# Hybrid conv-attention network on eight cores: the experts' first weights loaded at an earlier signal, the output bias split in four steps, and two pieces of rounding work moved from VectorE to ScalarE

## The chip, the cores and the metric

The kernel runs on all 8 cores of one Trainium2 chip. Each core gets all eight images, with its own one first, and all weights, and hands back its own image. The metric is the device time of the slowest core in microseconds. The kernel before takes 549.38 us (median of 3 runs, 549.04 to 549.95).

## The reference

Six layers, each added to the residual stream: a gated wavelet convolution, an attention with relative positions over eight images, a dynamic-convolution attention, an 8-bit quantised feed-forward layer, a causal attention and a mixture of experts. The last two need only the core's own image. The change lies in the fourth layer and reaches the fifth:

```
h   = einsum('bnc,hc->bnh', xq, fq_weight(w1_smoothed)) + b1
h   = gelu(h)                                   # 192 -> 768 channels
hq  = fq_act_sym(h)      # scale = max|h| / 127, round, clip; over all tokens
out = einsum('bnh,ch->bnc', hq, fq_weight(w2)) + b2
out = fq_act_asym(out)   # needs the min and max of the whole output
...
qkv = layernorm(t) @ w_attn + b_attn            # causal attention of one image
...
out = sum over e of comb[:, e] * (gelu(xt @ w1_e) @ w2_e)    # 16 experts
```

## The kernel before

The program is written by hand, engine by engine, in one block: what an engine does, and in which order, is the order of its code, and the engines meet on semaphores. SyncE (SP) issues nearly all DMAs, in order, each behind its waits.

**The hidden layer.** There are 2048 tokens, in four blocks (`nb`) of 512, and 768 hidden channels, in six tiles (`j`) of 128. The products go through Gelu on ScalarE (ACT, L1852) into `hid`, and VectorE (DVE) takes the largest magnitude of each (L2504). `f_w1q` counts three pairs of quantised weight tiles (L2482 to L2484); the last pair comes early in the hidden layer.

**Quantising it.** When the largest value of all is known, DVE makes the scale and its reciprocal, `f(42)` and `f(43)` (L2530, L2531), which raises `f_hs` to 3. Each of the 24 tiles (512 tokens by 128 channels) is then rounded by a multiply and the addition of a large constant, and afterwards clipped or shifted into `hq` in bf16. Who rounds which channel tile: j = 0 and 1 ACT (L1871), which also makes their `hq` (L1875); j = 3, 4, 5 GpSimd (POOL, L958); j = 2, called `SHARED`, DVE itself for blocks 0 and 1 (L2537, `round_shared`) and ACT for blocks 2 and 3. DVE makes `hq` of j = 2 to 5 (L2547, `quantise_hidden`). `f_hround` counts ACT's roundings, and `act_firsts(nb)` says how many came before block nb.

**The output of the layer.** TensorE (PE) multiplies image by image: two halves of 128 tokens, each with six matmuls over j (L1409) and one more that adds the bias (L1412). The bias is divided by the scale and split into bf16 parts that add up to it: the rows from 0, from 64 and from 96 on of `f_bias` hold the first, second and third part (L2552 to L2557, `split_bias`, six DVE steps, each waiting for the one before). The first bias matmul waits for `f_hs` 4. DVE scales each output with `f_s2row` while it takes the maximum (L2562, `output_largest`, from `f_hs` 5 on; `f_s2row` is itself multiplied by the scale at L2577) and then takes the minimum (L2569). The final scale needs all eight images. DVE then quantises its own image's output and normalises it for the causal attention (up to L1980).

**The experts' first weights.** `L3_ffn_w1` (192 by 3072) is loaded into `m_raw` by three transfers (L750, L752), of 1536 KB, 768 KB and 768 KB. Before the change SP issues them once `f_hq_ready` is 16, that is when DVE has quantised every block. DVE splits these weights into two parts in four halves (`split_w1`: a bit mask at L2601, a subtraction at L2605), and ACT rounds each half (`round_w1`, L1885 and L1883). DVE does this right behind the norm of the causal attention. ACT has one half ahead of each pair of copies of queries and keys (L1893, L1895) from the projections on PE (L1425). DVE starts the masks of the causal attention (L2629) only when its four halves are done. The experts' second weights (L756) are loaded after that, behind `f_done`.

The loop that splits, with its waits:

```
dve.wait_ge(w1_raw, 16 * 3)
after(dve, w1_top, n)      # ACT has rounded half n - 1
after(dve, w1_low, n)      # DVE has subtracted half n - 1
```

Of the kernel before, what the change touches and what calls it, by code (L numbers as in the profile page):

```python
# [5 lines left out]
def conv_attn_hybrid_kernel(nc, A, out):  # L6
# [47 lines left out]
    with ctx:  # L54
# [274 lines left out]
        def act_firsts(nb):  # L329

            return 2 * nb + max(nb - 2, 0)

# [288 lines left out]
        def _(sp):  # L621
# [126 lines left out]

            sp.wait_ge(f_hq_ready, 4 * NBLK)
            sp.dma_start(m_raw[0], A["L3_ffn_w1"][0:P, :]).then_inc(w1_raw, 16)  # L750
# [223 lines left out]
        def _(pe):  # L974
# [428 lines left out]
            for b in range(NB):  # L1403
                pe.wait_ge(f_hq_ready, 4 * (b // 2 + 1))
                pe.wait_ge(f_hq_act, 2 * (b // 2 + 1))
                for st in range(2):
                    part = ps[:, b, st * C:(st + 1) * C]
                    for j in range(NJ):
                        nc.tensor.matmul(part, hq[:, j, b * S + st * P:b * S + (st + 1) * P], f_w2t[:, j, :], start=j == 0, stop=False)  # L1409
                    if b == 0:  # L1410
                        pe.wait_ge(f_hs, 4)
                    last = nc.tensor.matmul(part, f_spread, f_bias, start=False, stop=True)  # L1412
                last.then_inc(f_omm, 1)
# [153 lines left out]
        def _(act):  # L1567
# [299 lines left out]
            for nb in range(NBLK):  # L1867
                cols = slice(nb * BLK, (nb + 1) * BLK)
                first = (SHARED,) * (nb >= 2) + ACT_BOTH
                for j in first:  # L1870
                    nc.scalar.activation(hid[:, j, cols], hid[:, j, cols], ACT.Identity, bias=fs[:, 60:61],  # L1871
                                         scale=fs[:, 43:44]).then_inc(f_hround, 1)
                for n, j in enumerate(ACT_BOTH):
                    act.wait_ge(f_hround, act_firsts(nb) + len(first) - 1 + n)
                    nc.scalar.activation(hq[:, j, cols], hid[:, j, cols], ACT.Identity, bias=fs[:, 61:62]).then_inc(f_hq_act, 1)  # L1875
            load_table(ACT.Exp)

# [82 lines left out]
        def _(dve):  # L1960
# [572 lines left out]

            def round_shared(nb):

                cols = slice(nb * BLK, (nb + 1) * BLK)
                step(vec.tensor_scalar(hid[:, SHARED, cols], hid[:, SHARED, cols], f(43), MAGIC, ALU.mult, ALU.add))  # L2537

            def quantise_hidden(nb, js):

                cols = slice(nb * BLK, (nb + 1) * BLK)
                for j in js:
                    if j in POOL_FIRST:
                        dve.wait_ge(f_hround_pool, KC * NBLK // 2 + 3 * nb + POOL_FIRST.index(j) + 1)
                    elif nb >= 2:
                        dve.wait_ge(f_hround, act_firsts(nb) + 1)
                    vec.tensor_scalar(hq[:, j, cols], hid[:, j, cols], MAGIC + 127.0, MAGIC, ALU.min, ALU.subtract).then_inc(f_hq_ready, 1)  # L2547

            def split_bias():

                rest = f_w1s[:, 0, :]
                step(vec.tensor_scalar(f_b2row, f_b2row, f(43), None, ALU.mult))  # L2552
                step(vec.tensor_copy(f_bias, f_b2row))
                step(vec.tensor_tensor(rest[64:P, :], f_b2row[64:P, :], f_bias[64:P, :], ALU.subtract))
                step(vec.tensor_copy(f_bias[64:P, :], rest[64:P, :]))
                step(vec.tensor_tensor(rest[96:P, :], rest[96:P, :], f_bias[96:P, :], ALU.subtract))
                vec.tensor_copy(f_bias[96:P, :], rest[96:P, :]).then_inc(f_hs, 1)  # L2557

# [12 lines left out]

            round_shared(0)
            quantise_hidden(0, (2,))
            split_bias()
            quantise_hidden(0, (3, 4, 5))
            round_shared(1)
            vec.tensor_scalar(f_s2row, f_s2row, f(42), None, ALU.mult).then_inc(f_hs, 1)  # L2577
            quantise_hidden(1, (2, 3))
# [164 lines left out]
```

## Time and profile before

| | |
|---|---|
| median of 3 runs | 549.38 us (549.04 to 549.95) |
| the profiled execution's own time | 549.89 us |
| span of its slowest core, core 5 | 548.2 us |
| spans of the eight cores | 534.7 to 548.2 us |
| PE busy | 425.2 us, 78% |
| DVE busy | 377.7 us, 69% |
| ACT busy | 238.3 us, 43% |
| POOL busy | 162.6 us, 30% |
| chain that ended last | PE 43%, DVE 25%, SP's queue 8%, DMA 8%, POOL 5%, ACT 5% |

The span runs from the first to the last instruction of a core; the execution's own time is 1.7 us longer than the longest span. The busy shares are averages over the whole program. The change lies between about 408 and 475 us of core 5, so what counts is who waits for whom in that stretch. The "chain that ended last" follows the waits back from the last instruction.

### The profile page before, as it was taken

To read this page: it belongs to the slowest core of one execution; us is meant where nothing else is said; L and a number is where in the kernel's file an instruction comes from. 1 tells how busy PE (TensorE), PEld (TensorE's weight loads), DVE (VectorE), ACT (ScalarE), POOL (GpSimd) and SP (SyncE) were. 2 spreads that over 40 slices of the span, in tenths; PEclk is the share of its full clock that TensorE was granted. 3 is DMA by queue.
4 is the path that set the end of the run, shared out by engine and by line. 5 is a ranking of instruction groups with operands and counts; after the bars stand their busy time and mean duration, and the time that the engine had idled before them with its cause. 6 is when DMAs were issued, how large, how long until landed. Compare 5 with 4: busy or idle time off the path is not lost.

```text
span 548.2 us, 7539 instructions; the slowest of 8 cores (534.7 to 548.2 us)
## 1 busy us (share of the span) xinstructions
PE 425.2 (78%) x2545; PEld 313.1 (57%) x2545; DVE 377.7 (69%) x860; ACT 238.3 (43%) x491; POOL 162.6 (30%) x206
## 2 busy tenths in 40 slices
PE   3468799989778998899977799965456265675997
PEld 3343347369555766567755578954432262453896
DVE  4899637555776675776678797796588885942432
ACT  3455432152145557767853113222458721741331
POOL 5110114230106000554246974788210701000100
PEclk9669879788779798999997999989859596666799
DMA  5400005745686553450054745460000029200000
GB/s 132 102 3 1 0 0 174 236 126 177 211 246 188 146 132 87 99 126 2 17 154 149 224 153 179 156 193 26 1 0 1 0 82 246 77 1 0 1 2 16
DMA packets 36146, 52.97 MB, mean 97 GB/s; under 512 B 6374, under 2 KB 32060, under 8 KB 35084
## 3 DMA queue, kind: packets, MB, share of 16 engines
q1 hardware_dynamic: 34108, 48.95, 31.4%
q10 hardware_dynamic: 2000, 3.54, 2.1%
q8 instruction: 21, 0.34, 0.3%
q14 instruction: 17, 0.14, 0.1%
HBM read 37.42 MB, written 12.44 MB: 91 GB/s over the span
## 4 chain that ended last, share of the span: by engine, by line
PE 43%; DVE 25%; SPq 8%; DMA 8%; POOL 5%; issue 5%; ACT 5%; ACTq 0%; DVEq 0%; POOLq 0%
PE ps L1208 6%; PE ps L1283 4%; PE ps L1223 4%; PE ps L1551 3%; SPq L614 3%; DMA arena<-in_L_ffn_w_dram 3%; PE ps L1541 3%; PE ps L1266 3%; DVE arena L2504 2%; DMA q_slot<-nmx_rows 2%; PE ps L1306 2%; PE ps L1019 2%; PE ps L1049 2%; SPq L602 2%; SPq L626 2%
## 5 line engine op out<-in xcount | busy, mean ns | idle before, releaser
L2001 DVE TENSOR_REDUCE nmx<-ps 128x2 f32<-128x512 f32 x96 | 63.3, 678 | 31.5 <-PE ps L988 31.0
L1575 ACT ACTIVATE arena<-ps 128x512 f32<-128x512 f32 x96 | 56.1, 589 | 50.4 <-PE ps L1006 49.8
L988 PE MATMUL ps<-k_slot,q_slot 112*128 112x256 f32 x192 | 47.1, 336 | 3.2 <-ACT arena L1711 2.3
L1006 PE MATMUL ps<-q_slot,k_slot 114*128 114x256 f32 x192 | 45.7, 325 | 4.5 <-DMA q_slot<-nmx_rows 3.6
L988 PEld LDWEIGHTS ps<-k_slot,q_slot 112*128 112x128 f32 x192 | 33.7, 215 | 12.2 <-issue 4.6
L888 POOL TENSOR_TENSOR arena<-arena 96x256 f32<-96x256 f32 x30 | 22.7, 791 | 55.3 <-ACT arena L1756 55.3
L1006 PEld LDWEIGHTS ps<-q_slot,k_slot 114*128 114x128 f32 x192 | 32.4, 208 | 10.6 <-ACT arena L1575 5.0
L1208 PE MATMUL ps<-arena,wqkv 96*96 96x512 f32 x64 | 35.8, 718 | 2.1 <-ACT arena L1646 2.1
L2365 DVE TENSOR_TENSOR arena<-arena 128x1728 f32<-128x1728 f32 x16 | 32.6, 2052 | 0.2 <-DMA arena<-v_rows 0.2
L1019 PE MATMUL ps<-arena 128*17 128x256 f32 x384 | 26.6, 396 | 0.0
L1756 ACT ACTIVATE arena<-arena,dw_sb 96x256 f32<-96x256 f32 x60 | 26.6, 496 | 0.0
L2708 DVE SCALAR_TENSOR_TENSOR res<-ps,arena,res 128x192 f32<-128x192 f32 x32 | 11.9, 413 | 20.5 <-PE ps L1551 20.5
L1319 PE MATMUL ps<-arena,ident 128*128 128x192 f32 x108 | 21.9, 364 | 5.3 <-DVE arena L2365 5.1
L1223 PE MATMUL ps<-arena,rel_bd 96*96 96x128 f32 x128 | 23.0, 353 | 2.5 <-DVE arena L2254 2.5
L1283 PE MATMUL ps<-arena 96*96 96x256 f32 x108 | 24.3, 378 | 0.0
L1319 PEld LDWEIGHTS ps<-arena,ident 128*128 128x128 f32 x108 | 20.4, 216 | 6.1 <-DVE arena L2365 6.0
L813 POOL TENSOR_TENSOR gsm<-gsm,negh 96x8 f32<-96x8 f32 x4 | 7.0, 1741 | 56.4 <-DVE gsm L2110 56.4
L1223 PEld LDWEIGHTS ps<-arena,rel_bd 96*96 96x96 f32 x128 | 20.0, 186 | 6.5 <-issue 4.2
L1208 PEld LDWEIGHTS ps<-arena,wqkv 96*96 96x96 f32 x64 | 11.9, 193 | 20.5 <-issue 19.9
L860 POOL TENSOR_TENSOR rstd<-veps,negh 128x2 f32<-128x2 f32 x2 | 1.4, 700 | 64.4 <-DVE veps L1974 64.4
L1283 PEld LDWEIGHTS ps<-arena 96*96 96x96 f32 x108 | 17.4, 162 | 5.1
L1551 PE MATMUL ps<-arena 128*128 128x192 f32 x96 | 19.6, 341 | 0.7 <-DVE res L2708 0.6
(359 smaller groups left out, 1057.6 us busy)
## 6 DMA issues: line engine op xcount, KB each, us to landing
arena<-v_rows SPq DMA_DIRECT2D x16, 864.0 KB, 6.6
q_slot<-scr_q_top SPq DMA_DIRECT2D x12, 192.0 KB, 4.4
k_slot<-scr_k_top SPq DMA_DIRECT2D x12, 192.0 KB, 3.8
arena<-in_L_ffn_w_dram SPq DMA_DIRECT2D x1, 2304.0 KB, 16.0
q_slot<-arena SPq DMA_DIRECT2D x18, 96.0 KB, 2.9
res<-in_x_dram SPq DMA_DIRECT2D x4, 384.0 KB, 6.4
v_rows<-arena SPq DMA_DIRECT2D x8, 192.0 KB, 2.2
arena<-in_L_ffn_w_dram SPq DMA_DIRECT2D x1, 1536.0 KB, 9.8
```

The costliest lines, as they stand in the source:

```text
L988: last = nc.tensor.matmul(ps[:, SCORE_BANKS[j % 3], st * S:(st + 1) * S], q[0:-2, st * P:(st + 1) * P], k[0:-2, :], start=True, stop=True)
L1006: last = nc.tensor.matmul(ps[:, 2 + i % 2, tt * S:(tt + 1) * S], k[:, tt * P:(tt + 1) * P], q[:, :], start=True, stop=True)
L1019: last = nc.tensor.matmul(ps[32 * n:32 * n + V1_WIDE, 4, 0:S], values(i // NH, tt, i % NH), probs[:, i % 8, tt * S:(tt + 1) * S], start=tt ...
L1208: last = nc.tensor.matmul(ps[0:CH, bank, :], wqkv[0:CH, k, at:at + CH], xn[0:CH, k, n * BLK:(n + 1) * BLK], start=k == 0, stop=k == KC - 1)
L1223: last = nc.tensor.matmul(o, rel_bd[:, int(what == "rw"), i:i + IMG, :].rearrange("p k n -> p (k n)"), rhs, start=True, stop=True)
L1283: last = nc.tensor.matmul(ps[0:CH, CONV_BANK[b], kc * S:(kc + 1) * S], merged_all[:, kc, k, :], qpad[0:CH, kc, b, k:k + S], start=k == 0, ...
L1319: nc.tensor.matmul(bank, ident[:, :], windows[half % 4][:, k, :], start=k == 0, stop=False)
L1551: last = nc.tensor.matmul(ps[:, 4 + e % 2, t * C:(t + 1) * C], m_hb[:, m % 4, t * P:(t + 1) * P], m_w2[:, m, :], start=m == ch[0], stop=m ...
L1575: nc.scalar.activation(probs[:, i % 8, :], ps[:, 2 + i % 2, :], ACT.Exp).then_inc(a.p_ready, 1)
L1756: last = nc.scalar.activation(taps[:, kc, n, :], qpad[0:CH, kc, b, n:n + S], ACT.Identity, scale=dw_sb[:, kc, n:n + 1])
L2001: vec.tensor_reduce(mine, ps[:, SCORE_BANKS[j % 3], :].rearrange("p (t s) -> p t s", s=S), AX, ALU.max, negate=True).then_inc(a.mx_ready, 1)
L2365: vec.tensor_tensor(by_head, by_head, kern[:, half, :, :].rearrange("p h k -> p k h").unsqueeze(3).to_broadcast([P, KW, NH, D]), ALU.mult) ...
```

## The change

It does three things.

1. SP issues the three loads of the experts' first weights when `f_w1q` is 3 and no longer when `f_hq_ready` is 16.
2. `split_bias` has four steps in place of six (the multiplication by `f(43)` is part of the steps and writes bf16 at once, and the last subtraction writes bf16 itself). It stands behind all four quantisations of the first block, where it stood behind the first of them.
3. ACT rounds tile j = 2 for blocks 0 and 1 too, so `round_shared` is gone from DVE. ACT, not DVE, multiplies `f_s2row` by the scale, behind its part of the first block. The first bias matmul waits for `f_hs` 5.

```
         def act_firsts(nb):
-            return 2 * nb + max(nb - 2, 0)
+            return 3 * nb
...
-            sp.wait_ge(f_hq_ready, 4 * NBLK)
+            sp.wait_ge(f_w1q, 3)
             sp.dma_start(m_raw[0], A["L3_ffn_w1"][0:P, :]).then_inc(w1_raw, 16)
...
                     if b == 0:
-                        pe.wait_ge(f_hs, 4)
+                        pe.wait_ge(f_hs, 5)
...
-                first = (SHARED,) * (nb >= 2) + ACT_BOTH
+                first = (SHARED, *ACT_BOTH)
...
+                if nb == 0:
+                    nc.scalar.activation(f_s2row, f_s2row, ACT.Copy, scale=fs[:, 42:43]).then_inc(f_hs, 1)
             load_table(ACT.Exp)
...
-            def round_shared(nb):
-
-                cols = slice(nb * BLK, (nb + 1) * BLK)
-                step(vec.tensor_scalar(hid[:, SHARED, cols], hid[:, SHARED, cols], f(43), MAGIC, ALU.mult, ALU.add))
-
             def quantise_hidden(nb, js):
...
-                    elif nb >= 2:
+                    else:
                         dve.wait_ge(f_hround, act_firsts(nb) + 1)
...
             def split_bias():
                 rest = f_w1s[:, 0, :]
-                step(vec.tensor_scalar(f_b2row, f_b2row, f(43), None, ALU.mult))
-                step(vec.tensor_copy(f_bias, f_b2row))
-                step(vec.tensor_tensor(rest[64:P, :], f_b2row[64:P, :], f_bias[64:P, :], ALU.subtract))
+                step(vec.tensor_scalar(f_bias, f_b2row, f(43), None, ALU.mult))
+                step(vec.scalar_tensor_tensor(out=rest[64:P, :], in0=f_b2row[64:P, :], scalar=fs[64:P, 43:44], in1=f_bias[64:P, :],
+                                              op0=ALU.mult, op1=ALU.subtract))
                 step(vec.tensor_copy(f_bias[64:P, :], rest[64:P, :]))
-                step(vec.tensor_tensor(rest[96:P, :], rest[96:P, :], f_bias[96:P, :], ALU.subtract))
-                vec.tensor_copy(f_bias[96:P, :], rest[96:P, :]).then_inc(f_hs, 1)
+                vec.tensor_tensor(f_bias[96:P, :], rest[96:P, :], f_bias[96:P, :], ALU.subtract).then_inc(f_hs, 1)
...
-            round_shared(0)
-            quantise_hidden(0, (2,))
+            quantise_hidden(0, (2, 3, 4, 5))
             split_bias()
-            quantise_hidden(0, (3, 4, 5))
-            round_shared(1)
-            vec.tensor_scalar(f_s2row, f_s2row, f(42), None, ALU.mult).then_inc(f_hs, 1)
             quantise_hidden(1, (2, 3))
```

DVE from the scale to the first output, in the kernel before. The names are tiles (nearly all of them parts of one tensor, `arena`), the figures partitions by columns, and the last figure of a row a repeat:

```order
L2537 TENSOR_SCALAR arena<-arena 128x512
L2547 TENSOR_SCALAR arena<-arena 128x512
L2552 TENSOR_SCALAR arena<-arena 128x192
L2553 CAST arena<-arena 128x192
L2554 TENSOR_TENSOR arena<-arena 64x192
L2555 CAST arena<-arena 64x192
L2556 TENSOR_TENSOR arena<-arena 32x192
L2557 CAST arena<-arena 32x192
L2547 TENSOR_SCALAR arena<-arena 128x512 x3
L2537 TENSOR_SCALAR arena<-arena 128x512
L2577 TENSOR_SCALAR arena<-arena 128x192
L2547 TENSOR_SCALAR arena<-arena 128x512 x2
```

The same stretch of DVE in the changed kernel, where L2544 is the quantisation and L2549 to L2553 split the bias:

```order
L2544 TENSOR_SCALAR arena<-arena 128x512 x4
L2549 TENSOR_SCALAR arena<-arena 128x192
L2550 SCALAR_TENSOR_TENSOR arena<-arena 64x192
L2552 CAST arena<-arena 64x192
L2553 TENSOR_TENSOR arena<-arena 32x192
L2544 TENSOR_SCALAR arena<-arena 128x512 x2
```

The four quantisations of block 0 stand together ahead of the bias; two roundings (L2537), two bias steps and the step on `f_s2row` (L2577) are gone.

ACT from the last Gelu on, with the difference marked:

```order
 L1852 ACTIVATE arena<-ps,arena 128x512 x2
-L1871 ACTIVATE arena<-arena 128x512 x2
+L1871 ACTIVATE arena<-arena 128x512 x3
 L1875 ACTIVATE arena<-arena 128x512 x2
-L1871 ACTIVATE arena<-arena 128x512 x2
+L1877 ACTIVATE arena<-arena 128x192
+L1871 ACTIVATE arena<-arena 128x512 x3
 L1875 ACTIVATE arena<-arena 128x512 x2
```

Blocks 0 and 1 have one rounding more each, and L1877 (`f_s2row`) lies between them.

SP's last issues ahead of the output, with what they wait for:

```order
 L724 DMA arena<-v_rows 128x1728 [waits sp_added]
-L750 DMA arena<-in_L_ffn_w_dram 128x3072 [waits f_hq_ready]
+L750 DMA arena<-in_L_ffn_w_dram 128x3072 [waits f_w1q]
 L752 DMA arena<-in_L_ffn_w_dram 64x3072 x2
 L756 DMA arena<-in_L_ffn_w_dram 128x24x192 [waits f_done]
```

The order of the issues is the same; only the signal in front of L750 is another. L724 is the last window of the dynamic convolution, which is done before the feed-forward layer begins.

## Rows read from the trace of the kernel before

**Rows 1.** Spans and granted clock of cores 3 and 5
```profile
core 3: 547.8 us, clock 0.844
core 5: 548.2 us, clock 0.851
```

**Rows 2.** Timeline, DVE, core 5: start, length, line, operation, count [idle before <-releaser]
```profile
407.23 1.00 DVE L2482 TENSOR_SCALAR arena<-arena 128x192 f32<-128x192 f32 x4
...
429.23 0.74 DVE L2552 TENSOR_SCALAR arena<-arena 128x192 f32<-128x192 f32 x1
...
433.53 1.89 DVE L2547 TENSOR_SCALAR arena<-arena 128x512 bf16<-128x512 f32 x3
...
436.84 1.16 DVE L2547 TENSOR_SCALAR arena<-arena 128x512 bf16<-128x512 f32 x2
...
440.04 0.56 DVE L2562 CUSTOM_DVE_ANT_1 arena<-ps,arena 128x384 f32<-128x384 f32 x1 [0.75 <-PE ps L1412]
```

**Rows 3.** Timeline, ACT and POOL, core 5, the same stretch
```profile
427.98 1.52 ACT L1871 ACTIVATE arena<-arena 128x512 f32<-128x512 f32 x2 [4.81 <-DVE arena L2531]
428.04 9.68 POOL L958 TENSOR_SCALAR arena<-arena 128x512 f32<-128x512 f32 x12 [16.94 <-DVE arena L2531]
429.41 1.32 ACT L1875 ACTIVATE arena<-arena 128x512 bf16<-128x512 f32 x2
...
433.26 2.21 ACT L1871 ACTIVATE arena<-arena 128x512 f32<-128x512 f32 x3
```

**Rows 4.** Timeline, PE, core 5: output blocks of the feed-forward layer
```profile
435.48 1.14 PE L1409 MATMUL ps<-arena 128*128 128x192 bf16 x6 [7.92 <-DVE arena L2547]
436.41 0.37 PE L1412 MATMUL ps<-arena 128*128 128x192 bf16 x1
...
446.62 0.67 PE L1409 MATMUL ps<-arena 128*128 128x192 bf16 x6 [0.73 <-DVE arena L2547]
```

**Rows 5.** Chain that ended last, core 5: start, length, what
```profile
447.54 16.03 DMA arena<-in_L_ffn_w_dram
```

**Rows 6.** Timeline, core 5: norm, projections and weight split of the causal attention
```profile
457.52 0.81 DVE L1980 TENSOR_SCALAR useg<-res,mv,rstd 128x192 f32<-128x192 f32 x2 [0.82 <-POOL rstd L860]
459.52 0.59 ACT L1623 ACTIVATE arena<-ps 96x512 f32<-96x512 f32 x1 [17.96 <-PE ps L1088]
460.16 7.07 PE L1425 MATMUL ps<-arena,wqk 96*16 96x256 f32 x96 [0.68 <-ACT arena L1623]
463.59 0.96 DVE L2601 TENSOR_SCALAR arena<-arena 128x1536 int32<-128x1536 int32 x1 [5.25 <-DMA arena<-in_L_ffn_w_dram]
464.58 1.48 ACT L1885 ACTIVATE mw_top<-arena 128x1536 fp32r<-128x1536 f32 x1 [4.47 <-DVE arena L2601]
464.59 1.76 DVE L2605 TENSOR_TENSOR mw_low<-arena 128x1536 fp32r<-128x1536 f32 x1
...
472.25 0.96 DVE L2601 TENSOR_SCALAR arena<-arena 128x1536 int32<-128x1536 int32 x1
...
475.03 0.30 DVE L2629 CUSTOM_DVE_ANT_0 ps<-ps,causal 128x128 f32<-128x128 f32 x1
```

**Rows 7.** Timeline, core 3, the same stage
```profile
463.14 8.47 PE L1425 MATMUL ps<-arena,wqk 96*16 96x256 f32 x96 [0.68 <-ACT arena L1623]
...
464.93 0.96 DVE L2601 TENSOR_SCALAR arena<-arena 128x1536 int32<-128x1536 int32 x1 [3.62 <-DMA arena<-in_L_ffn_w_dram]
...
476.38 0.30 DVE L2629 CUSTOM_DVE_ANT_0 ps<-ps,causal 128x128 f32<-128x128 f32 x1
```

**Rows 8.** Stretches, core 5: PE, PEld, DVE, ACT, POOL busy, PEclk, DMA share, GB/s
```profile
464.00:466.00 2.00, 2.00 (x44) 0.97 (x40) 1.97 (x2) 1.42 (x2) 0.00 (x0) 1.00 1.10 327
438.00:440.00 2.00, 2.00 (x16) 1.90 (x14) 1.24 (x4) 2.00 (x4) 0.00 (x0) 0.57 0.00 0
472.00:474.00 2.00, 1.57 (x12) 0.93 (x12) 1.83 (x3) 1.13 (x3) 0.00 (x0) 0.50 0.00 0
476.00:494.00 18.00, 13.88 (x94) 10.04 (x95) 10.84 (x54) 9.75 (x29) 0.00 (x0) 0.59 0.01 1
```

## The prediction
> **What bounds the kernel now.** I read four views in this order: the spans of all cores, the chain that ended last, the timelines of the engines between 405 and 480 us, and the same timelines on the other cores. Two cores matter for the metric: core 5 with the longest span and core 3, 0.4 us behind it [rows 1]. In the chain of core 5 one piece stands out: a transfer of the experts' first weights, 16.03 us long, from 447.54 to 463.57 [rows 5]. DVE had finished the norm at 458.33 (457.52 + 0.81) and then sat idle for 5.25 us until that transfer had landed [rows 6]. On core 3 the same idle time is 3.62 us [rows 7]. Behind it stand the four halves of `split_w1` and, behind those in DVE's order, the masks of the causal attention, at 475.03 on core 5 and 476.38 on core 3 [rows 6, 7]. So this is a true wait on the path.
>
> Earlier, from 428 to 440 us, the path is DVE's. The bias split runs from 429.23 to 433.53, where the other three quantisations of block 0 follow. PE, idle for 7.92 us, starts its first output block only at 435.48 [rows 2, 4]. DVE takes its second output at 440.04, after 0.75 us of waiting for PE [rows 2].
>
> **Part 1: VectorE, ScalarE and the bias (items 2 and 3).** All engines start at 427.98, where ACT begins [rows 3]. ACT now rounds tile 2 first, at 0.76 us a piece (1.52 / 2), so DVE can start its first quantisation at about 428.78. While POOL is busy (428.04 to 437.72) a quantisation takes 0.63 us (1.89 / 3) [rows 2, 3]. Four of them end at about 431.35; POOL's three tiles come every 0.81 us (9.68 / 12) from 428.85 on and hold up none. The six bias steps took 4.30 us (433.53 - 429.23), 0.72 each [rows 2]. The new `scalar_tensor_tensor` does not occur in this form; between 0.63 (a quantisation) and 1.1 (that and half of it again, as it reads two tensors) I take 0.74, the length of the first bias step, to which it is nearest in size. So four steps cost about 2.9 us and end at 434.3. The first bias matmul starts at 434.35, not 436.41 [rows 4]: **2.05 us earlier**. Its new partner in the wait, `f_s2row` on ACT, is ready long before: three roundings (2.21) and two conversions (1.32) at a pitch of 3.34 from 427.98 end at 431.3, and a step on 128x192 costs less than the 0.66 of a conversion on 128x512 [rows 3].
>
> PE does its first six matmuls from 431.4 on, so the wait lies in front of the bias, with the rest of block 0 and the three following halves behind it in PE's queue. From the bias matmul to DVE's second output it took 3.63 us (440.04 - 436.41) [rows 2, 4]. The new one comes at 437.98 if that stays. DVE gets there in time: 434.3, two quantisations (1.16), one output (0.64 with the accumulator read, an estimate from the 0.56 of the row), two more quantisations (1.16, as POOL is still busy) make 437.3. From there DVE's work per image is unchanged, so the 2.05 us carry on to the norm. I take off 0.15 for PE's clock. In 438 to 440 us it was granted 0.57, so it rose from the lower level (1.2 GHz) to the upper only near 439.7, after PE had been at work since 435.48 [rows 4, 8]; if it rises no sooner now, the third image, ready for DVE at 439.6 by DVE's own pace, is late by up to 0.5. Part 1: **-1.9 us**, between -2.1 and -1.3.
>
> What ACT pays is hidden: two more roundings of 0.76 and the step on `f_s2row`, up to 2.2 us in all; its four blocks ended at about 440.05 (433.26 + 2 x 3.4) and now end by 442.2. PE needs that block only for images 6 and 7, from 446.6 on, and there it waits for DVE's last quantisations [rows 4], which will come at about 444.7. That cover is 2.5 us; were it gone, ACT's delay would show one for one. The table load behind it has 16 us of idle time.
>
> The Trainium skill speaks against some of this. Rows first: inside POOL's run a quantisation takes 0.63 us, and POOL's operations 0.81 [rows 2, 3]. The Trainium skill (SBUF, "SBUF: two separate sides") says that such DVE operations and GpSimd share a port pair as an exclusive lock, the second one blocked for the whole instruction of the first. By it, eight DVE operations in a row would each sit out one of POOL's and cost far more than the 5.5 us of my sum. The measured 1.89 us for three say that it does not go that far; I keep the rows and make this rival A.
>
> **Part 2: the transfer (item 1).** SP's queue is empty from the last window on, so the load starts when the last weight pair is quantised, at 408.23 (407.23 + 1.00) [rows 2]. With the 17 us that it took it lands near 425.5, some 31 us before anyone needs it. The same DVE and ACT operations took as long with a DMA share of 1.10 as with 0.00: the mask step took 0.96 both at 463.59 and at 472.25 [rows 6, 8]. So I cost the transfer's new place at nothing.
>
> The gain is not the 5.25 us, since ACT is next. I take the start of the projections, L1425 (460.16 before, 458.26 now), as zero. DVE's norm ends at -1.83, so the first mask step runs -1.8 to -0.83 and its subtraction to 0.97. ACT ends the norm copy at -0.05 and rounds the first half until 1.43 (1.48). The second mask step waits for that round: 1.45 to 2.4, subtraction to 4.2. ACT, however, has the first queries and keys in between. PE gives the keys at 3.4 (L1425 needs 1.7 for each of six groups at 1.2 GHz, and 0.85 at 2.4; 7.07 is about two groups slow and four fast) [rows 6]. So ACT rounds half 2 from 3.8 to 5.25, and DVE's third mask step starts at 5.27, subtraction to 8.0. ACT rounds half 3 until 7.75, DVE's fourth half runs 8.05 to 10.8. The first attention mask then starts at **10.85**, where it was 14.87 on core 5 (475.03 - 460.16): **-4.0 us**. On core 3 it was 13.24: **-2.4 us** [rows 7]. Where the projections take 8.47 us as on core 3, the keys of the second group come at 6.8, and the start slips to 11.4. The scores are hardly late: the value projections, by an estimate as long as two groups of L1425 at the upper clock (1.7), and twelve score matmuls, 1.6 even at the lower clock [rows 8], end by 7.07 + 3.3 = 10.4, and the first head's by 9.5. I take the middle, 11.1: -3.7 on core 5 and -2.1 on core 3.
>
> **Sum.** Core 5: -1.9 - 3.7 = -5.6, a span of 542.6. Core 3: -1.9 - 2.1 = -4.0, a span of 543.8. Core 3 becomes the slowest, because its transfer was the less late. The profiled execution would take 549.89 - 548.2 + 543.8 = 545.5. It lies 0.5 above the median of 549.38, so the forecast is **545.0 us**, 4.4 us or 0.8% faster.
>
> **Rivals.**
> A. *Part 1 gives nothing*: VectorE loses each meeting with GpSimd: each operation takes one of POOL's, 0.81, and its own, 0.25 for 128x192 without POOL (1.00 / 4) [rows 2, 3], 1.1 with a gap; eight of them end the bias at 428.8 + 8.8 = 437.6, and its matmul comes 1.2 us later than before (437.65 against 436.41). The rule above would bring this. For it: the lengthened steps. Against: 0.63 us each in the rows. It gives 545.0 + 1.9 + 1.2 = 548.1; with half of the meetings lost 546.5. Chance 0.08.
> B. *The clock stays up*: with projections, scores and turns closer together PE may keep the upper clock. It had 0.50 in 472 to 474 us and 0.59 on the mean of 476 to 494, with PE busy for 13.9 us [rows 8]. At the full clock that work takes 13.9 x 0.59 = 8.2 us, 5.7 less; at most half of it can be on the path, as ACT's exponents and DVE's masks alternate with it (10.8 and 9.8 us busy). So up to 2.5 us more: 542.5. Against: gaps of some 2 us stay in PE's work, while scores wait for the masks. Chance 0.13.
> C. *Slower*: the transfer, now under the hidden layer (408 to 425 us), slows Gelu and maxima there, which are on the path. 16 us of them lie under it, so a slowdown of 27% eats the 4.4 us, and above that the kernel is slower; at 35% it takes 550.6. Against: the equal lengths of 0.96 with and without traffic. Chance 0.03.
> D. *The load does not move*: SP is held by something else, and only part 1 is left: 549.4 - 1.9 = 547.5. Against: the issue order, which puts nothing between. Chance 0.02.
> The forecast has 0.70, and 0.04 is left for what I do not see.
>
> **Range and chances.** The bounds of part 1 (0.8), the spread of part 2 between 10.85 and 11.4 and which core is last (core 5 at 542.6 in its span, core 3 at 543.8, or one that had waited less) give 543.6 to 546.5. With B in full and half of A the range is 542.5 to 547.3. A change of 0.2% (1.1 us, 548.3) is about what can be told from none: faster 0.92, within 0.2% 0.04, slower 0.04.
>
> **What would show it.** DVE's idle time before the first mask step is gone, and its four mask steps stand some 3.2, 3.8 and 2.8 us apart, held by ACT and PE. The first bias matmul stands 6.6 us behind the scale (8.6 before). The masks start near 41.5 us behind the scale on every core (47.25 on core 5 and 45.1 on core 3 before). The hidden layer's maxima keep their length. Wrong would be: POOL in front of the first quantisations, PE waiting for ACT's `hq` at image 6, or longer Gelus.

## The result, and the profile after

| | before | after |
|---|---|---|
| median, same chip, four runs each | 549.66 us (549.04 to 556.74) | 542.99 us (542.68 to 543.6) |
| ratio of the two | | 0.9895 [0.986, 0.993] |
| the profiled execution's own time | 549.89 us | 542.68 us |
| span of its slowest core | 548.2 us, core 5 | 541.0 us, core 0 |
| spans of the eight cores | 534.7 to 548.2 us | 533.7 to 541.0 us |

The changed kernel is 6.7 us faster by the medians and 1.05% by the ratio, which leaves out executions in which part of the chip was in its slower state. The forecast was 545.0 with a range of 542.5 to 547.3: the sign and the range held, and the gain is 2.3 us larger than its 4.4. Two later comparisons of the same two kernels gave 5.9 and 5.5 us by the medians, so about 1 us of the 6.7 is scatter between comparisons.

First the spans of the profiled execution of after. Core 3, which the prediction saw as the last, is in the middle:

```profile
core 0: 541.0 us, clock 0.852
core 1: 537.7 us, clock 0.848
...
core 3: 535.8 us, clock 0.850
...
core 5: 535.2 us, clock 0.844
```

The timeline of core 0 around the quantisation, with DVE, PE, POOL and ACT together (start, length, engine, line, operation, count, idle before and releaser). L2533 is the reciprocal of the scale:

```profile
427.23 0.16 DVE L2533 RECIPROCAL arena<-arena 128x1 f32<-128x1 f32 x1
427.49 9.89 POOL L958 TENSOR_SCALAR arena<-arena 128x512 f32<-128x512 f32 x12 [16.94 <-DVE arena L2533]
428.35 2.19 DVE L2544 TENSOR_SCALAR arena<-arena 128x512 bf16<-128x512 f32 x4 [0.95 <-ACT arena L1871]
430.46 0.67 DVE L2549 TENSOR_SCALAR arena<-arena 128x192 bf16<-128x192 f32 x1
430.79 0.44 ACT L1877 ACTIVATE arena<-arena 128x192 f32<-128x192 f32 x1
431.16 0.72 DVE L2550 SCALAR_TENSOR_TENSOR arena<-arena 64x192 f32<-64x192 f32 x1
431.92 0.64 DVE L2552 CAST arena<-arena 64x192 bf16<-64x192 f32 x1
432.59 0.73 DVE L2553 TENSOR_TENSOR arena<-arena 32x192 bf16<-32x192 f32 x1
433.38 0.34 PE L1412 MATMUL ps<-arena 128*128 128x192 bf16 x1 [1.24 <-DVE arena L2553]
434.99 0.56 DVE L2558 CUSTOM_DVE_ANT_1 arena<-ps,arena 128x384 f32<-128x384 f32 x1 [0.50 <-PE ps L1412]
437.12 0.56 DVE L2558 CUSTOM_DVE_ANT_1 arena<-ps,arena 128x384 f32<-128x384 f32 x1 [0.88 <-PE ps L1412]
439.36 0.56 DVE L2558 CUSTOM_DVE_ANT_1 arena<-ps,arena 128x384 f32<-128x384 f32 x1 [0.54 <-PE ps L1412]
440.97 0.55 DVE L2558 CUSTOM_DVE_ANT_1 arena<-ps,arena 128x384 f32<-128x384 f32 x1
```

Read it from above. DVE does four quantisations in 2.19 us while POOL is running, and four bias steps of 0.64 to 0.73. The first bias matmul starts at 433.38, 6.15 behind the scale (8.64 on the mean of the cores before). Then the brackets change sides: on this core DVE waits for PE at three outputs running, 1.92 us in all, where core 5 had waited once before, 0.75, at the second output [rows 2]. From the fourth output on DVE sets the pace again, 1.61 us an output.

Stretches of core 0 say why PE is late (length, then busy PE, PEld, DVE, ACT, POOL, then PEclk, DMA share and GB/s). 0.50 is the lower of the two clock levels, 1.2 GHz:

```profile
409.00:421.00 12.00, 9.44 (x43) 3.74 (x41) 9.77 (x11) 11.38 (x12) 1.54 (x3) 1.00 0.93 246
436.00:438.00 2.00, 2.00 (x15) 1.90 (x14) 1.12 (x4) 2.00 (x4) 1.38 (x2) 0.50 0.00 0
438.00:440.00 2.00, 2.00 (x19) 1.94 (x17) 1.46 (x6) 2.00 (x4) 0.00 (x0) 0.68 0.00 0
470.25:488.25 18.00, 13.88 (x95) 9.74 (x96) 10.55 (x54) 9.73 (x29) 0.00 (x0) 0.53 0.00 1
476.00:494.00 18.00, 12.26 (x100) 7.76 (x95) 8.08 (x36) 6.75 (x19) 0.00 (x0) 0.69 0.00 1
```

PE had sat idle for 1.24 us in front of the bias at 433.38, and the clock rises only between 438 and 440, nearly where it rose before [rows 8]. That is not so on every core. Here is the stretch from 10.5 to 11.5 us behind the scale, on core 0 and then on core 2, whose scale came at 421.60:

```profile
437.73:438.73 1.00, 1.00 (x8) 0.95 (x7) 1.00 (x3) 1.00 (x3) 0.00 (x0) 0.50 0.00 0
```

```profile
432.10:433.10 1.00, 1.00 (x15) 1.00 (x13) 1.00 (x3) 1.00 (x3) 0.00 (x0) 1.00 0.00 0
```

On cores 2, 3 and 4 the clock is up by 10.8 us behind the scale, DVE does not wait for the third output, and the norm ends 28.2 to 28.5 us behind the scale. On the other five the clock rises at 11.6 to 12.1, DVE waits 0.4 to 0.5 there, and the norm ends at 28.9 to 29.0.

The row of 409 to 421 us shows the transfer in its new place under the hidden layer: DMA 0.93 busy, 246 GB/s.

SP's queue and the causal attention, core 0:

```profile
407.71 0.33 SPq L750 DMA_DIRECT2D arena<-in_L_ffn_w_dram  x1
...
455.45 0.81 DVE L1982 TENSOR_SCALAR useg<-res,mv,rstd 128x192 f32<-128x192 f32 x2 [0.83 <-POOL rstd L860]
456.19 1.15 DVE L2593 TENSOR_SCALAR arena<-arena 128x1536 int32<-128x1536 int32 x1
457.94 1.47 ACT L1887 ACTIVATE mw_top<-arena 128x1536 fp32r<-128x1536 f32 x1
458.09 7.87 PE L1425 MATMUL ps<-arena,wqk 96*16 96x256 f32 x96 [0.68 <-ACT arena L1623]
459.50 0.96 DVE L2593 TENSOR_SCALAR arena<-arena 128x1536 int32<-128x1536 int32 x1 [0.38 <-ACT mw_top L1887]
461.77 0.38 ACT L1897 ACTIVATE arena<-ps 128x256 f32<-128x256 f32 x1 [1.32 <-PE ps L1425]
462.05 1.48 ACT L1887 ACTIVATE mw_top<-arena 128x1536 fp32r<-128x1536 f32 x1
463.62 0.96 DVE L2593 TENSOR_SCALAR arena<-arena 128x1536 int32<-128x1536 int32 x1 [1.36 <-ACT mw_top L1887]
466.50 0.96 DVE L2593 TENSOR_SCALAR arena<-arena 128x1536 int32<-128x1536 int32 x1
469.28 0.30 DVE L2621 CUSTOM_DVE_ANT_0 ps<-ps,causal 128x128 f32<-128x128 f32 x1
```

The idle time of 5.25 us in front of the first mask step [rows 6] is gone; the step follows the norm at once. What is late next is in the brackets of the third step: DVE waits 1.36 for ACT's round, and ACT had waited 1.32 for the keys. The causal mask starts 11.19 us behind the projections.

**Where the time went, on all cores.** One core can mislead here, so I took the same marks on all eight, in us behind the scale's reciprocal; each is the mean of the eight cores of one profiled execution:

| | bias matmul | 2nd output | norm ends | first mask step | causal mask | mask behind projections | end of the core |
|---|---|---|---|---|---|---|---|
| before | 8.64 | 12.22 | 30.58 | 34.32 | 45.76 | 13.36 (11.92 to 14.87) | 117.1 |
| after | 6.15 | 9.89 | 28.71 | 28.63 | 41.72 | 11.19 (11.19 to 11.20) | 113.3 |

So 1.9 us of the gain are there at the norm, 4.0 at the causal mask, and 3.8 at the end. The wait for the transfer had been another on every core, from 2.30 to 5.25 us. The length of the transfer accounts for that: from the first issue to the last landing it took 14.0 us on core 6 and 17.0 on core 5, while the norm ended 11.75 us behind that issue on both. In the changed kernel the mask's distance is the same on all eight to 0.01 us.

### The profile page after: what moved, and what is told of

It reads as the page before. It is cut to its first block, busy times and chain, and to the rows that moved or that the text cites. A ratio compares the mean times of both kernels' runs of the same rounds, so it can differ in the third digit from the quotient of the medians.

```text
span 541.0 us, 7538 instructions; the slowest of 8 cores (533.7 to 541.0 us)
## 1 busy us (share of the span) xinstructions
PE 424.3 (78%) x2545; PEld 313.5 (58%) x2545; DVE 374.9 (69%) x855; ACT 239.4 (44%) x494; POOL 162.2 (30%) x206
## 4 chain that ended last, share of the span: by engine, by line
PE 46%; DVE 26%; issue 6%; SPq 6%; POOL 5%; ACT 5%; DMA 4%; ACTq 0%; DVEq 0%; POOLq 0%
PE ps L1208 6%; PE ps L1283 4%; PE ps L1223 4%; PE ps L1551 3%; SPq L614 3%; PE ps L1541 3%; PE ps L1266 3%; DMA q_slot<-nmx_rows 3%; PE ps L1049 2%; PE ps L1019 2%; PE ps L1006 2%; DVE arena L2506 2%; PE ps L988 2%; PE ps L1306 2%; SPq L626 2%
## 5 line engine op out<-in xcount | busy, mean ns | idle before, releaser
L2367 DVE TENSOR_TENSOR arena<-arena 128x1728 f32<-128x1728 f32 x16 | 34.3, 2164 | 0.0
L1319 PE MATMUL ps<-arena,ident 128*128 128x192 f32 x108 | 21.9, 365 | 5.3 <-DVE arena L2367 5.1
L909 POOL TENSOR_TENSOR arena<-arena 128x768 f32<-128x768 f32 x7 | 16.0, 2286 | 14.2 <-DVE arena L2367 14.0
```

The lines of the kernel that those rows point to most:

```text
L1319: nc.tensor.matmul(bank, ident[:, :], windows[half % 4][:, k, :], start=k == 0, stop=False)
L2367: vec.tensor_tensor(by_head, by_head, kern[:, half, :, :].rearrange("p h k -> p k h").unsqueeze(3).to_broadcast([P, KW, NH, D]), ALU.mult) ...
```

## The experiments

Twelve kernels ran. Edits are against the changed kernel unless said otherwise, and "behind the scale" means the marks of the table above.

**The kernels unchanged, again.** The prediction rests on one execution of before; these three say how much one execution can tell. The first is the kernel before, the other two the changed kernel:

> The kernel before, unchanged, run again to see how far its cores spread from one execution to the next. Theory J (what the prediction did not hold, about 2 us more than the 4.4, is a spread upstream of the change): the time at which the slowest core knows the hidden layer's scale lies anywhere between 424 and 431 us, and its spans between 545 and 549. Theory S (the change itself makes the slowest core reach that point earlier): the slowest core has it at 428 to 431 us in every execution of this kernel, and its time stays at 549 +- 0.5.

> The changed kernel, unchanged, on the same chip as the other three, so that its parts can be set against it. J: 543 to 544, ratio to the kernel before 0.988 to 0.993. S: ratio 0.988 +- 0.001.

> The changed kernel once more, as the partner of the next three on this chip, and to settle how much of the 5.3 us (mean over the cores) lies behind the scale. The traces give 4.15 us behind it. If the rest is spread, the mean of the cores' spans comes out nearer 538.5 than 537.4; if it is real, 537.4 again.

| | median | ratio | mean span of all cores | slowest core's span | end behind the scale |
|---|---|---|---|---|---|
| before, again | 550.16 | 1.0007 [0.9975, 1.0039] | 542.8 ± 0.4 | 548.8 | 117.8 |
| after, again | 543.99 | 0.9892 [0.9848, 0.9935] | 537.8 ± 0.2 | 542.2 | 113.2 |
| after, third | 543.1 | 0.9898 [0.9853, 0.9943] | 537.4 ± 0.3 | 542.0 | 113.4 |

The mean span of all cores (here with its standard error over the runs) repeats to some 0.4 us, better than that of the slowest core. By it the change is worth 5.0 us, each kernel after set against the kernel before of its own comparison (542.7 ± 0.2 beside "after, again", 542.3 ± 0.4 beside "after, third"; a third value is 541.7 ± 0.3, so up to 1 us can lie between comparisons). The 5.3 of the expectation above mixed two of them; the 537.4 that it expected of a real difference did come out. The slowest core gains a little more, since its lead over the mean fell from 5.0 to 6.1 us to 4.4 to 4.6. The marks behind the scale repeat to 0.3 us on the mean; in before the masks behind the projections differ by 0.5 between its two profiles and the end by 0.7.

Not so the scale's own time. It came between 419 and 432.5 us by core in the two profiles of before, and between 420 and 430 in the three of after. The latest core had it at 431.25 and 432.5 in before, and at 427.2, 428.8 and 429.9 in after. Neither theory comes out of this whole. Against S, the slowest core of before had the scale at 427.8 in one profile and 432.5 in the other, and its time ran from 548.0 to 553.5. Against J, that same 432.5 and a span of 551.9 lie outside what it allowed.

**One part each.** The kernel before with nothing but the load moved, and the changed kernel with the load moved back:

```
 e3_load_only (against the kernel before)
-            sp.wait_ge(f_hq_ready, 4 * NBLK)
+            sp.wait_ge(f_w1q, 3)
 e4_rest_only
-            sp.wait_ge(f_w1q, 3)
+            sp.wait_ge(f_hq_ready, 4 * NBLK)
```

> Only the earlier load; bias split, roundings and scale row as before. If the two parts add up (2.2 us on the mean of the cores from the load, 1.9 from the rest, by the two traces): the masks of the causal attention start 11.2 us behind the first projection on every core, the first bias matmul 8.6 us behind the scale as before, and the time is 2.5 to 4 us below the kernel before (ratio 0.993 to 0.9955). Rival: the load is worth nothing alone, because the transfer was late only for a DVE that is itself early: ratio above 0.998.

> Everything but the earlier load: the transfer is issued behind the last quantisation again. First bias matmul 6.15 us behind the scale. The transfer is issued 1.9 us earlier and takes as long, so the end of the transfer moves along and the gain is kept: ratio 0.9965 (about -1.9 us). Rival: the transfer's end is set by all eight cores sharing the memory and does not move; then DVE's idle time before the first mask step grows by 1.9 us and the ratio is 0.999 to 1.

| | mean span | slowest core's span | ratio | norm ends | causal mask | mask behind projections | end behind the scale |
|---|---|---|---|---|---|---|---|
| load only | 540.3 ± 0.5 | 545.8 | 0.9972 [0.9936, 1.0008] | 30.53 | 43.68 | 11.32 | 115.0 |
| rest only | 540.7 ± 0.4 | 545.4 | 0.9953 [0.9924, 0.9982] | 28.71 | 44.65 | 14.11 | 115.6 |

Behind the scale the load is worth 2.4 us and the rest 1.9 (from 117.4, the mean of the two profiles of before); together 4.3, where both give 4.1. On the mean span it is 2.5 and 2.1, with 5.0 for both. The load's ratio missed the 0.993 to 0.9955 that was expected, and its interval does not tell it from no change; the masks, 2.1 to 2.3 us sooner behind the scale, do. In the rest alone the norm ends 1.9 us sooner and the transfer is issued 2.0 us sooner, 16.8 us behind the scale (18.8 before). DVE on core 2 of that kernel:

```profile
456.74 0.81 DVE L1982 TENSOR_SCALAR useg<-res,mv,rstd 128x192 f32<-128x192 f32 x2 [0.82 <-POOL rstd L860]
...
463.40 0.96 DVE L2593 TENSOR_SCALAR arena<-arena 128x1536 int32<-128x1536 int32 x1 [5.84 <-DMA arena<-in_L_ffn_w_dram]
```

The wait is 5.84 us on this core and 4.5 on the mean of the eight, where the two profiles of before had 3.7 and 4.2. So the first mask step came only 1.1 to 1.4 us sooner behind the scale (33.20 against 34.32 and 34.58). The transfer itself took 16.4 us from its first issue to its last landing on the mean of the cores, against 15.5 and 16.0. Whether it is longer for a reason is not shown, as one kernel's cores differ by 3 us. At the end of the cores the whole 1.9 us is there again. So a part of the earlier norm seems lost at the masks while the transfer is late, but that is not clear of the scatter.

**PE's clock in front of the outputs.** Twenty matmuls, whose products are overwritten by the outputs, keep PE busy ahead of the first output block:

```
+            for n in range(20):
+                nc.tensor.matmul(ps[:, 0, 0:C], f_w2t[:, 0, 0:P], f_w2t[:, n % NJ, :], start=True, stop=True)
```

> The changed kernel with 20 more matmuls of 192 columns on PE between the scale and the first output block; their products go to a bank that the first block overwrites. Theory (the 2.5 us at the bias matmul shrink to 1.9 at the norm, because PE still runs at the lower clock when DVE comes for the third image): the granted clock is up before the second image, DVE's waits of 0.9 and 0.5 us for PE in front of the second and third output shrink, the norm ends 28.0 to 28.3 us behind the scale on all cores (28.2 to 29.0 now), and the mean of the cores falls by 0.3 to 0.8. Rival (DVE's own pace sets the norm): nothing changes but the matmuls.

On three cores of eight the clock was up sooner for a while. Core 1 first, whose scale came at 425.2; then core 3, with the scale at 425.7; last core 4 of the changed kernel run again, without the twenty matmuls, with the scale at 424.1:

```profile
429.00:431.00 2.00, 0.66 (x6) 0.44 (x6) 1.90 (x4) 2.00 (x4) 2.00 (x4) 1.00 0.00 0
434.00:436.00 2.00, 2.00 (x20) 1.95 (x19) 1.29 (x5) 2.00 (x4) 1.37 (x2) 0.75 0.00 0
```

```profile
434.00:436.00 2.00, 2.00 (x14) 1.90 (x13) 1.12 (x5) 2.00 (x4) 1.87 (x3) 0.50 0.00 0
```

```profile
432.88:434.88 2.00, 2.00 (x21) 1.95 (x20) 1.13 (x4) 2.00 (x4) 1.35 (x2) 0.76 0.00 0
```

On cores 1, 6 and 7 the clock was up from 3.0 to 6.4 us behind the scale and again from 9.8, and the norm ended at 28.0; on the other five it rose at 11.7 to 12.0 and the norm ended at 28.9 to 29.0. But the last line shows the same rise, 8.8 to 10.8 us behind the scale, without these matmuls. In the three profiles of the unchanged kernel it comes at 9.8 to 10.9 on ten cores of 24, with the norm at 28.2 to 28.6. So of the 0.9 us between the two groups, at most 0.2 (28.0 against 28.2) can be put down to the matmuls, and the mean norm is where it was (28.61, against 28.65 to 28.76 unchanged). The groups part before the scale is known: in these four profiles the clock fell 2.8 to 3.9 us ahead of the scale on every core with the early rise, and 5.0 to 5.4 ahead on every other. Why it falls at one time or the other is not shown. The late rise costs a core up to 0.8 us of part 1, and 0.5 on the mean of the eight. As a whole the kernel is no faster: 544.14 us, ratio 0.9908 [0.9867, 0.9948].

**The bias split: its steps and its place.** The old six steps in the new place, and the new four in the old place, behind the first tile:

```
 e9_six_steps (split_bias of the kernel before)
+                step(vec.tensor_scalar(f_b2row, f_b2row, f(43), None, ALU.mult))
+                step(vec.tensor_copy(f_bias, f_b2row))
...
 e10_split_behind_first_tile
-            quantise_hidden(0, (2, 3, 4, 5))
+            quantise_hidden(0, (2,))
             split_bias()
+            quantise_hidden(0, (3, 4, 5))
```

> The changed kernel with the six old steps of the bias split in the new place. Each step took 0.72 us in the kernel before beside POOL. Theory (the steps stand one for one on the way to the first bias matmul): bias matmul 7.5 us behind the scale on every core (6.15 now), second output about 1.3 us later, 11.2. Rival (with the tiles ready PE has other work to hide it): second output within 0.3 of 9.89.

> The changed kernel with the four bias steps back behind the first tile's quantisation, the other three behind them. DVE does the same work until both are done, so the first bias matmul is bound by the tiles instead: the bias is ready near 4.5, the tiles at 6.1 us behind the scale, then PE's six matmuls, 0.93, come first: bias matmul at 7.0 to 7.1 (6.15 now) and second output 10.7. Theory (the place is worth PE's first six matmuls, 0.9 us): as said. Rival (the place is worth nothing, only fewer steps count): bias matmul at 6.2.

Two steps more cost 1.34 us at the bias matmul (7.49) and 0.9 at the norm (29.61): 0.67 a step. The second output comes at 11.21, as expected. The old place costs 1.5 at the bias matmul, as much again (7.67, where 7.0 to 7.1 were expected), 1.4 at the second output (11.28, where 10.7 was expected) and 0.9 at the norm (29.58). Core 1 of the second kernel shows the reason, with its scale at 426.30:

```profile
430.32 0.73 DVE L2553 TENSOR_TENSOR arena<-arena 32x192 bf16<-32x192 f32 x1
431.08 2.98 DVE L2544 TENSOR_SCALAR arena<-arena 128x512 bf16<-128x512 f32 x5
433.04 1.14 PE L1409 MATMUL ps<-arena 128*128 128x192 bf16 x6 [6.97 <-ACT arena L1875]
433.97 0.37 PE L1412 MATMUL ps<-arena 128*128 128x192 bf16 x1
```

The bias was ready at 431.05 (430.32 + 0.73), but now PE's six matmuls need the quantisations behind it, and take 1.14 themselves ahead of the bias. (The line names ACT, whose `hq` was done at 429.96; three quantisations of 0.60 from 431.08 on end near 432.9.) With the split last, these six lie under the bias steps. One run each (545.28 and 543.28 us) gives no ratio.

**ACT between the keys.** ACT rounds the second half ahead of the first copy of keys, so that the round no longer waits for PE:

```
+                if g == 0:
+                    round_w1(0, 1)
...
-                round_w1(*divmod(g + 1, 2))
+                if g:
+                    round_w1(*divmod(g + 1, 2))
```

> The changed kernel with ACT's second rounding of the experts' weights ahead of its first copy of keys. Theory (the four halves are paced by ACT's order of work now): the second round no longer waits for the keys, the third mask step starts 1.0 us earlier, the first attention mask starts 10.1 us behind the first projection (11.19 now), mean of the cores 0.6 to 1.1 less. Rival (DVE's own 2.73 us a half sets the pace): 11.2 as before.

Core 2 of it, DVE and then two stretches of its engines:

```profile
458.31 0.96 DVE L2596 TENSOR_SCALAR arena<-arena 128x1536 int32<-128x1536 int32 x1 [0.37 <-ACT mw_top L1887]
461.19 0.96 DVE L2596 TENSOR_SCALAR arena<-arena 128x1536 int32<-128x1536 int32 x1
464.83 0.96 DVE L2596 TENSOR_SCALAR arena<-arena 128x1536 int32<-128x1536 int32 x1 [0.89 <-ACT mw_rest L1885]
```

```profile
468.58:486.58 18.00, 13.21 (x106) 9.26 (x110) 11.51 (x56) 10.40 (x31) 0.00 (x0) 0.72 0.00 1
472.00:476.00 4.00, 1.80 (x19) 1.02 (x17) 2.62 (x14) 2.61 (x8) 0.00 (x0) 0.92 0.00 0
```

And core 0 of the changed kernel as far behind its first mask as the second of these rows:

```profile
473.67:477.67 4.00, 2.93 (x19) 1.79 (x17) 1.49 (x8) 1.48 (x5) 0.00 (x0) 0.50 0.00 0
```

The third step no longer waits (spacing 2.9 in place of 4.1), which settles what held it; but the fourth now waits 0.89 for ACT, and the masks start 10.62 us behind the projections where 10.1 were expected. The end of the core comes 2.4 us sooner behind the scale, 110.9, four times what the masks gained. The stretches show what came with it: from 4.4 to 8.4 us behind the first mask PE was granted 0.92, against 0.50 on core 0 of after, and over 18 us from 1 us behind it 0.72, against 0.53 (0.71 and 0.58 on the mean of the eight cores). On six of the cores the time from the masks to the output projection fell from 23.4 to 21.9 us, and what follows that projection is 0.9 us shorter on them too. On the other two, where the masks came soonest (10.1 and 10.4), it took 23.4 and 22.9. So the higher clock and the shorter stretch go together; what raised the clock no run takes apart. Ratio 0.986 [0.9809, 0.9912], 542.03 us.

**Two halves later.** DVE splits only two halves ahead of the causal masks, the third where it waits for scores, the fourth behind the last normalisation; PE does the scores ahead of the values. ACT's second round stands ahead of the first keys, as in the kernel above. An extract of the edit:

```
-            for half in range(4):
+            for half in range(2):
...
+                if u:
+                    split_w1(1, 0)
...
+            split_w1(1, 1)
```

> The changed kernel with only the first two halves of the split ahead of the masks; the third goes into DVE's wait for the fourth group of scores, the fourth behind the last normalisation, with ACT's rounds moved along; the first scores on PE ahead of the value projections. Theory (the split stands on the path only because of where it stands, and the attention has idle time on DVE and ACT for it): first mask 7.7 to 8.5 us behind the first projection (11.19 now), the rest of the attention no longer than 24 us (23.4 now), mean of the cores 2 to 3 less. Rival (the halves only move the wait: the masks of the fourth group and the last normalisation come late): the stretch from first mask to output projection grows by as much as is saved.

This kernel has the lowest time of all: 541.39 us, ratio 0.9841 [0.9787, 0.9895], mean span 534.0 ± 0.4, 3.4 us below the changed kernel (2 to 3 were expected). It cannot be told from the kernel above, with 534.5 ± 0.6. The masks start 8.63 us behind the projections (7.7 to 8.5 expected), and from the first mask to the output projection it takes 22.8 us on the mean, 0.5 less than in the changed kernel. So the rival, a stretch that grows by what is saved, did not come about, except on one core with 25.4 us, where PE was granted 0.64 in it (0.85 on the other seven). The timeline of core 2 shows what the masks wait for:

```profile
458.30 0.96 DVE L2599 TENSOR_SCALAR arena<-arena 128x1536 int32<-128x1536 int32 x1 [0.37 <-ACT mw_top L1890]
...
465.53 0.30 DVE L2627 CUSTOM_DVE_ANT_0 ps<-ps,causal 128x128 f32<-128x128 f32 x1 [4.48 <-PE ps L1446]
...
474.81 0.95 DVE L2599 TENSOR_SCALAR arena<-arena 128x1536 int32<-128x1536 int32 x1
```

Now DVE sits idle for 4.48 us until PE has scores: the bound of this stretch went from the weight split to the projections.

**Its pieces.** The later halves without the exchange of scores and values, and all of it with the twenty matmuls:

> As e8, but with the value projections ahead of the scores again. PE ends the values 9.1 to 9.3 us behind the first projection, so the masks start at 9.6 to 10 (8.6 in e8, 11.19 in the changed kernel). If the first masks set the time, mean of the cores 1.0 above e8; if PE's clock does (no break between projections and turns), as low as e8 or lower, as in e7.

> e8 with the 20 matmuls of e6. On three of eight cores of e6 the norm came 0.9 us earlier. If that holds, mean of the cores 0.3 to 0.5 below e8; if it was chance, as e8.

Later halves alone: masks at 10.00, end at 112.0 behind the scale (110.1 with the exchange), mean span 536.1 ± 0.2, ratio 0.9909 [0.9879, 0.9939]. From the first mask to the output projection it takes 22.8 us with and without the exchange. So most of the 1.9 us at the end is the first mask, 1.5 us later behind the scale. That speaks for the expectation's first case, though the mean lies 2.1 above the kernel with the exchange and not 1.0. Of the 2.56 us that the masks gained, 1.2 come from the halves together with ACT's round ahead of the keys, which alone gave 0.6, and 1.4 from the scores being first. The twenty matmuls add nothing that can be told: ratio 0.988 [0.9836, 0.9924], mean span 535.1 ± 0.5, with the norm 0.8 us sooner than elsewhere on two cores.

## Why the prediction came out as it did

**Part 1, -1.9 forecast, -1.87 measured at the norm, by two errors that cancel.** The bias matmul was to come 2.05 us sooner and came 2.49 sooner. Four quantisations took 2.19, 0.55 each, where I had 0.63: that is 0.3 of the difference. The new `scalar_tensor_tensor` took 0.72 (I took 0.74). But the term for PE's clock, 0.15, was too small: on five cores of eight DVE waits 0.4 to 0.54 for the third output, the "late by up to 0.5" that I had as a bound, and the norm ends 0.8 us later there than where the clock rose early, 0.5 on the mean. That the sum came out at the norm is luck. The upper bound that I set for the new step was also mis-added (0.63 and half of it again are 0.95, not 1.1), and nothing hung on it.

**What ACT pays was hidden**, as forecast: `f_s2row` took 0.44, and at image 6 PE waited for DVE's quantisation (0.73 us, L2544), not for ACT:

```profile
444.33 0.67 PE L1409 MATMUL ps<-arena 128*128 128x192 bf16 x6 [0.73 <-DVE arena L2544]
```

**Part 2, the masks 11.1 us behind the projections, measured 11.19 on every core.** The mask steps were to stand 3.2, 3.8 and 2.8 apart and stand 3.3, 4.1 and 2.9 apart. The gain at that mark is 2.2 us on the mean of the cores (13.36 before): the 3.7 of core 5 was that of the core with the longest wait. That ACT's place behind the keys holds the third step is shown by the kernel that takes it away.

**The transfer's new place costs nothing.** From the first Gelu to the scale it is 21.5 us in both kernels, and the middle one of 14 Gelus takes 1202 ns in both. That ends rival C. Rival D falls with the issue at 407.71; the three transfers landed 10.0, 12.9 and 15.7 us behind their own issues, the last at 424.33.

**Rival A is refuted**: 0.55 us a quantisation beside POOL, and POOL's operations 0.82 (9.89 / 12), against 0.81 before. The Trainium skill (SBUF, "SBUF: two separate sides") has the port pair that DVE operations of these kinds share with GpSimd as an exclusive lock, which blocks the second of them for the whole instruction of the first. This trace does not agree, as both engines run on side by side: a quantisation takes 0.17 us more beside POOL (0.38 without it, 0.75 for two) and nothing like 0.82, and the eight DVE operations from 428.35 to 433.32 take 4.97 us, where rival A had 8.8.

**Rival B did not happen in the change, though a later kernel shows what it would give.** The 0.69 of core 0 in 476 to 494 us and the 0.59 before [rows 8] are not the same work, since the masks now start 5.75 us sooner than they did on core 5. As far behind the first mask, from 470.25 to 488.25 us, it is 0.53, and on the mean of the eight cores 0.58 (0.65 before), so the clock was no higher. From the masks to the output projection it took 23.4 us on the mean, no less than before (23.1). In the kernel with ACT's round moved, the masks came 0.6 us sooner, the clock was higher and the end came about 1.8 us sooner beyond that. That the one brought the other about is argued, not shown.

**The step that failed is the last one: "core 3 at 543.8".** The forecast took the scale of core 3, 431.25, from one execution as if it were part of the kernel, and added 112.5 behind it. In the profile of after core 3 spans 535.8 us and core 0 is last with 541.0. The 112.5 was nearly right (113.3). The 431.25 was not: the latest core of the three profiles of after had its scale at 427.2, 428.8 and 429.9. The metric is the largest of eight spans that scatter, and from a wait that differed by 3 us from core to core to one that is equal on all, the largest falls by more than the mean, here by 0.8 us or so. Counted by the mean it is 4.1 us behind the scale, near the 4.4 of the forecast, and about 0.9 us (± 0.4) ahead of the scale, in code that the change does not touch. Each part alone has the scale as late as before (mean span of all runs less end behind the scale in the profile: 425.3 and 425.1 us, and 425.3 for before), the changed kernel some 1 us sooner (423.6, 424.6 and 424.0). I know no mechanism for that, and comparisons differ by as much among themselves; **it stays open**. The rest of the 6.7 us, beyond the 5.0 of the mean and the 0.8 of the largest, did not come back in the two later comparisons.

## What to carry to other kernels

Where a wait for a transfer ends the path, read how long it is on every core: the slowest core's gain is that of the mean and a part of the difference between the cores, and the engine that is late next takes back some of it. Take times behind a common mark in the program, on all cores, and compare these first; they told parts of 2 us apart where medians of whole runs did not. Compare stretches at the same distance behind such a mark, too: at the same time of the program two kernels, or two cores, are at different work. And set a remedy against the unchanged kernel on all cores, since cores of one kernel alone part into groups that look like an effect.

## What the runs showed of the hardware

- The DVE quantisation of 128x512 took 0.38 us alone, 0.55 in a row of four beside POOL, and 0.63 in the row of three before. In the changed kernel, dependent steps on 128x192 and less took 0.64 to 0.73 each there, with no less for 32 partitions (0.73) than for 128 (0.67).
- A small step forward can come with a larger one from the granted clock: with the masks 0.6 us sooner the end came 2.4 us sooner, with PE granted 0.71 in place of 0.58, on the mean of the eight cores, over the 18 us from 1 us behind the first mask.
- In one and the same kernel PE's clock rose 9.8 to 10.9 us behind the scale on ten cores of 24 and at 11.6 to 12.1 on the rest, worth up to 0.8 us at the norm. Twenty matmuls in front of the output blocks added a short rise at 3.0 us on three cores of eight in one kernel and on two in another (2.7 to 2.9), and 0.2 us at most.
- Eight cores with the same program reach the same instruction up to 16 us apart (416.9 and 432.5 us in the kernel with the load alone), and not always the same core last.
